# A finer wait, earlier operands and four more groups in a seven-product expert layer

### What is the reference?

```python
g = jnp.einsum('bsd,edf->ebsf', h, Wg)          # h: 64 x 64 x 256, Wg, Wu: 8 x 256 x 1024, fp32
u = jnp.einsum('bsd,edf->ebsf', h, Wu)
expert_outs = jnp.einsum('ebsf,efd->ebsd', silu(g) * u, Wd)     # Wd: 8 x 1024 x 256
expert_output = jnp.einsum('be,ebsd->bsd', gating_probs, expert_outs)
shared = jnp.einsum('bsf,fd->bsd', silu(h @ Sg) * (h @ Su), Sd)
sg = shared_gate_prob[:, :, None]
return x + (1.0 - sg) * expert_output + sg * shared
```

### Which lines change?

FIRST goes from 8 to 4, so the four groups of the second expert (g = 4 to 7) take seven down products too, for which the second expert also gets the task s = -1, which loads and splits the four sums of down weights that P5, P6, P7 and P3 use, from `d`. Its tasks are numbered accordingly. PREP_LATER gives the three units of a task singly. P2 waits for the copy of P1 (p1_taken) where it waited for the sum of P1 and P5 (p15_added). On ScalarE the rounding of HT4 goes from f = 3 to f = 2, behind that of HT3. On VectorE add_p15 goes behind add_u2, the rest of HT2 goes ahead of add_u1, and the rest of HT4 goes ahead of that of HB22. The store of token operands goes from f = 2 to f = 5.

```diff
--- before.py
+++ after.py
@@ -72,7 +72,7 @@
     NU = NG * NF
     LAG = 2
 
-    FIRST, END = 2 * NP, NG - 1
+    FIRST, END = NP, NG - 1
 
     def seven(m):
 
@@ -204,13 +204,13 @@
 
         def task(k):
 
-            if k < 2 * NF:
-                return divmod(k, NF)
-            e, i = divmod(k - 2 * NF, NF + 1)
-            return e + 2, i - 1
+            if k < NF:
+                return 0, k
+            e, i = divmod(k - NF, NF + 1)
+            return e + 1, i - 1
 
         def task_of(e, s):
-            return e * NF + s if e < 2 else 2 * NF + (e - 2) * (NF + 1) + s + 1
+            return s if e == 0 else NF + (e - 1) * (NF + 1) + s + 1
 
         NK = task_of(NE, -1)
 
@@ -253,16 +253,15 @@
 
 
 
-        PREP_FIRST = ((0, 1, 2), (3, 4, 5), (6, 7, 8), (8, 9, 10), (11, 12, 13), (14, 15, 16), (16, 17, 18), (19, 20, 21))
-        PREP_LATER = (0, 4, 6, 8, 12, 14, 16, 20, 22)
+        PREP_FIRST = ((0, 1, 2), (3, 4, 5), (6, 7, 8), (8, 9, 10), (11, 12, 13), (14, 15, 16), (16, 17, 18), (19, 20, 21),
+                      (22, 22, 23))
+        PREP_LATER = ((0, 0, 0), (4, 4, 5), (6, 6, 7), (8, 8, 8), (12, 12, 13), (14, 14, 15), (16, 16, 16), (20, 20, 21),
+                      (22, 22, 23))
 
         def prep_units(k):
             e, s = task(k)
             base = (e - 1) * NP * NF + NF
-            if e == 1:
-                return [base + r for r in PREP_FIRST[s]]
-            r = base + PREP_LATER[s + 1]
-            return [r, r, r + 1]
+            return [base + r for r in (PREP_FIRST if e == 1 else PREP_LATER)[s + 1]]
 
         prepared = {}
         for k in range(NF, NK):
@@ -355,8 +354,8 @@
             def scratch_free(e, s):
 
                 if s < 0:
-                    if e > 2:
-                        sp.wait_ge(ds_landed, 16 * (e - 2))
+                    if e > 1:
+                        sp.wait_ge(ds_landed, 16 * (e - 1))
                 elif e > 1:
                     n = ((e - 1) * NP - 1) * NF + s
                     sp.wait_ge(gu_landed[n % 4], 16 * ((n - NF) // 4 + 1))
@@ -425,7 +424,7 @@
                     load_raw(k)
                 if 1 <= g < NP - 1 and f == 0:
                     load_whole(g + 1)
-                if 1 <= g < NP and f == 2:
+                if 1 <= g < NP and f == 5:
                     store_x(g)
                 if n < NF:
                     store_gu(n)
@@ -440,8 +439,7 @@
                 if m >= 0 and m // NF % NP == NP - 1 and m // NF // NP + 1 < NE:
                     e = m // NF // NP + 1
                     if m % NF == 2:
-                        if e > 1:
-                            load_ds(e)
+                        load_ds(e)
                         load_dn(e, 0)
                         load_dn(e, 1)
                     if m % NF >= 2:
@@ -519,7 +517,7 @@
                 o, a, raw = DOWN[p]
                 pe.wait_ge(olo_done[o], j + 1)
                 if raw is None:
-                    pe.wait_ge(ds_landed, 16 * (g // NP - 1))
+                    pe.wait_ge(ds_landed, 16 * (g // NP))
                     hi, lo = (ds_w[:, i, a * P:(a + 1) * P] for i in range(2))
                 else:
                     s, b = raw
@@ -529,8 +527,9 @@
                     bank_wait(0, g)
                 elif p == 5:
                     bank_wait(1, g)
-                elif p in (2, 6):
-
+                elif p == 2:
+                    pe.wait_ge(p1_taken, j + 1)
+                elif p == 6:
                     pe.wait_ge(p15_added, j + 1)
                 elif p == 3:
                     pe.wait_ge(p156_taken, j + 1)
@@ -779,7 +778,6 @@
                 if third:
                     round_operand(HT2, g)
                 if fourth:
-                    round_operand(HT4, g)
                     round_h(0, m)
                 if f == 1 and g > COPIED:
                     copy_sums(0, g - 1)
@@ -796,6 +794,7 @@
                         round_operand(HB21, g)
                     if third:
                         round_operand(HT3, g)
+                        round_operand(HT4, g)
                     if fourth:
                         act.wait_ge(p5_taken, g - FIRST + 1)
                         nc.scalar.copy(C22, total[:]).then_inc(total_copied, 1)
@@ -1028,8 +1027,8 @@
                     sum_h(HT2, g)
                     sum_h(HT4, g)
                     rest_operand(HB21, g)
-                    add_p15(g)
                 if fourth:
+                    rest_operand(HT4, g)
                     rest_operand(HB22, g)
                     add_total(g)
                 add_u2(n)
@@ -1039,8 +1038,10 @@
                     weight_sums(1)
                     lo_raws_first(1)
                     lo_sums(1)
+                if third:
+                    add_p15(g)
+                    rest_operand(HT2, g)
                 if fourth:
-                    rest_operand(HT4, g)
                     rest_h(0, m)
                     add_u1(n)
                     multiply(0, n)
@@ -1054,7 +1055,6 @@
                         rest_h(1, m)
                     multiply(0, n)
                     if third:
-                        rest_operand(HT2, g)
                         rest_operand(HT3, g)
                     multiply(1, n)
                 elif n < NU - 1:
```

### What did one profiled run look like?

The page is one execution under the profiler, slowest core; times in us unless marked ns, Lnnn a source line. Parts: engine busy times, 40 slices in busy tenths (PEclk is TensorE's granted clock), DMA queues, the critical chain, the costliest instruction groups (busy, mean ns, idle before and its releaser), DMA issues.

```text
span 2202.2 us, 29844 instructions
## 1 busy us (share of the span) xinstructions
PE 2171.7 (99%) x9447; PEld 1768.1 (80%) x9447; DVE 1645.5 (75%) x2693; ACT 1342.0 (61%) x2438; POOL 0.2 (0%) x4
## 2 busy tenths in 40 slices
PE   9999999999999999999999999999999999999999
PEld 7888788888777888878777877888777877788887
DVE  8877466767778777776787778776877778776667
ACT  6656555655666666665666666665666566665554
POOL 0000000000000000000000000000000000000000
PEclk9999999999999999999999999999999999999999
DMA  8888956797687866787778867786678767785542
GB/s 307 314 308 286 371 188 242 299 350 268 239 324 297 323 246 242 275 310 273 259 285 333 307 239 282 280 311 249 236 303 326 285 250 301 302 329 224 203 173 108
DMA packets 147146, 608.05 MB, mean 276 GB/s; under 512 B 11504, under 2 KB 27888, under 8 KB 134128
## 3 DMA queue, kind: packets, MB, share of 16 engines
q1 hardware_dynamic: 146848, 605.63, 74.0%
q10 hardware_dynamic: 144, 0.52, 0.1%
HBM read 467.17 MB, written 141.03 MB: 276 GB/s over the span
## 4 chain that ended last, share of the span: by engine, by line
PE 89%; DVE 6%; issue 2%; ACT 1%; DMA 1%; DVEq 0%; SPq 0%; ACTq 0%
PE gu_ps L482 19%; PE gu_ps L484 19%; PE gu_ps L483 19%; PE down_ps L493 9%; PE down_ps L494 9%; PE down_ps L495 9%; PE down_ps L540 2%; PE down_ps L541 1%; PE down_ps L542 1%; DVE hsum L812 1%; DVE hop L812 1%; DMA w_scratch<-split 1%; DVE u L979 1%; DVE h L987 1%; DVE split L812 1%
## 5 line engine op out<-in xcount | busy, mean ns | idle before, releaser
L482 PE MATMUL gu_ps<-xop,gu_w 128*128 128x512 f32 x2016 | 786.7, 390 | 6.9 <-ACT gu_ps L748 2.9
L484 PE MATMUL gu_ps<-xop,gu_w 128*128 128x512 f32 x2016 | 784.8, 389 | 0.0
L483 PE MATMUL gu_ps<-xop,gu_w 128*128 128x512 f32 x2016 | 784.8, 389 | 0.0
L973 DVE TENSOR_TENSOR u<-p_sb,gu_ps 128x512 f32<-128x512 f32 x288 | 197.5, 686 | 401.9 <-PE gu_ps L484 400.7
L987 DVE TENSOR_TENSOR h<-u,h 128x512 f32<-128x512 f32 x576 | 395.3, 688 | 94.9 <-ACT h L805 84.8
L482 PEld LDWEIGHTS gu_ps<-xop,gu_w 128*128 128x128 f32 x2016 | 378.4, 188 | 92.8 <-ACT gu_ps L748 5.6
L805 ACT ACTIVATE h<-gu_ps 128x512 f32<-128x512 f32 x288 | 172.1, 598 | 445.8 <-PE gu_ps L484 445.8
L484 PEld LDWEIGHTS gu_ps<-xop,gu_w 128*128 128x128 f32 x2016 | 378.4, 188 | 79.8
L483 PEld LDWEIGHTS gu_ps<-xop,gu_w 128*128 128x128 f32 x2016 | 378.5, 188 | 78.1
L812 DVE TENSOR_TENSOR hop<-h,hop 128x512 fp32r<-128x512 f32 x549 | 376.1, 685 | 27.5 <-ACT hop L686 26.8
L493 PE MATMUL down_ps<-hop,dn_w 128*128 128x512 f32 x936 | 364.3, 389 | 0.6 <-DVE hop L812 0.6
(11 more groups left out here) (62 smaller groups left out, 1328.8 us busy)
## 6 DMA issues: line engine op xcount, KB each, us to landing
gu_w<-w_scratch SPq DMA_DIRECT2D x280, 896.0 KB, 8.2
xop<-x_scratch SPq DMA_DIRECT2D x32, 3584.0 KB, 18.6
w_scratch<-split SPq DMA_DIRECT2D x128, 576.0 KB, 9.3
acc_scratch<-out_acc SPq DMA_DIRECT2D x32, 1024.0 KB, 10.1
out_acc<-acc_scratch SPq DMA_DIRECT2D x32, 1024.0 KB
stage<-w SPq DMA_DIRECT2D x72, 384.0 KB, 3.1
dn_w<-w_scratch SPq DMA_DIRECT2D x64, 256.0 KB, 8.6
x_scratch<-xop SPq DMA_DIRECT2D x4, 3584.0 KB, 15.6
```

The lines of the kernel that those rows point to most:

```text
L482: nc.tensor.matmul(out, gu_w[:, s, 0, c], xop[:, x, b, 0], start=first, stop=False, skip_group_check=True)
L483: nc.tensor.matmul(out, gu_w[:, s, 1, c], xop[:, x, b, 0], start=False, stop=False, skip_group_check=True)
L484: return nc.tensor.matmul(out, gu_w[:, s, 0, c], xop[:, x, b, 1], start=False, stop=True, skip_group_check=True)
L973: nc.vector.tensor_tensor(u2[:], p7_sb[:], gu_ps[:, BY, :], ALU.add).then_inc(u2_done, 1)
```

### How long did it take before?

| what | value |
|---|---|
| time, median of 3 runs | 2203.78 us (2203.37 to 2205.56) |
| the profiled execution: its own time, its span | 2203.95 us, 2202.2 us |
| PE busy | 2171.7 us (99%), 9447 matmuls |
| DVE busy | 1645.5 us (75%) |
| ACT busy | 1342.0 us (61%) |
| granted TensorE clock | 1.0 of full speed |
| DMA | 608.05 MB, mean 276 GB/s |
| chain that ended last | PE 89%, DVE 6%, issue 2%, ACT 1%, DMA 1% |

### Did it help?

The edit cost 3.4% of the run time.

The changed kernel takes 2280.49 us (median of 4 runs, 2278.07 to 2282.27) against 2204.63 us before in the same comparison: 1.0344 times as long, 95% interval 1.0326 to 1.0362. The profiled execution took 2278.07 us, its span is 2276.3 us, PE is busy 2184.2 us (96%) with 9435 matmuls, 12 fewer than before. The mean granted TensorE clock of the span is 0.981 of full speed where it was 1.0.

The account below looks back on a forecast made before the run. The prediction took TensorE to bound the kernel throughout. From 2203.8 us it took 37 for waits and 2.7 for fewer matmuls, and added 8 for later VectorE work: 2172 us, range 2165 to 2188.

Parts of the forecast that it names:

- Moves the preparation's rests out of the unit before: VectorE's rests of split weights, ahead of the P1 and P5 sums: moving them helps end P2's wait; no cost counted.
- The waits of P2, P6 and P4 nearly go: TensorE in seven-product groups: 1.7 us saved in 18 groups, 0.7 us in the other 9, 37 us.
- four more groups save 2.7 us: TensorE, four more groups with seven products: three matmuls fewer each, 12 x 0.226 = 2.7 us saved.
- The sum of P1 and P5 and the rest of HT2 ahead of add_u1: VectorE order: h2, HB22's rounding and the bank copy come later; 0.25 us allowed in 31 groups, 8 us lost.
- The later store and the ninth task cost nothing: Later store and second expert's ninth preparation task: they lie beside a full TensorE, no cost seen.
- The strongest way to not faster: Later HB22 on ScalarE holds up 31 groups by 1.3 us, 40 us, giving 2204 us; chance of within 0.2%: 0.05.

### Why was the prediction wrong?

The main cause of the 76 us: in two tasks of each of seven experts the change makes the rests of the split weights one unit, 7.5 us, after the rests of the task before, in the same buffer. The store that has to empty the buffer takes longer than that: in all 14 cases it was issued 2.5 us after VectorE began its rests and landed 9.8 to 12.2 us after that beginning, and VectorE had reached the next rests after 6.4 us. VectorE stops 14 times, 64.5 us, and HT1, ScalarE's copy and TensorE stop behind it; TensorE stands still 3.9 to 6.7 us each time and then loses 1.4 to 3.0 us more at half clock. (A third task of each expert is moved too, into the unit of its sums, but nine units after the rests before it; it never waits for a store.) With nothing but these rests put back a unit the kernel took 2176.45 us instead of 2280.49, and with nothing but this put into the kernel before it took 2286.93 instead of 2203.80. With these rests left where the change puts them, but those of the task before made a unit earlier, no store was waited for and the kernel took 2188.95. All three agree, so this cause is shown.

- *"Moves the preparation's rests out of the unit before", counted as pure gain.* This is the step that failed. It asked what the rests delay where they are taken from, P2's operands, and not what they wait for where they are put. It put the price of the new place at nothing, and it was 14 stops of VectorE, 64.5 us. The row to ask was on the page before (transfer, queue, count, KB each, median us from issue to landing):

```profile
w_scratch<-split SPq DMA_DIRECT2D x128, 576.0 KB, 9.3
```

  A unit is 33 matmuls of 0.227 us, 7.5 us. Two units held such a store: where the kernel before made rests two units apart, VectorE reached the second 13.8 us or more after it began the first, and waited for no store. One unit does not hold it. The old order of units 7 and 9, and 15 and 17, held two; 7 and 8, 15 and 16 hold one. The wait that couples them stands in the code, in `lo_sums`, ahead of the subtraction.
- *The waits of P2, P6 and P4 nearly go, 37 us, and four more groups save 2.7 us.* This was right. No wait of a seven-product matmul is left in the changed kernel, and a group without the stall runs 270 matmuls in 61 us where it ran 268 or 263. Counted in the traces by what a matmul starts more than 0.03 us later than 0.227 us behind the one before it, the seven-product matmuls lost 37 us in the kernel before and nothing in the changed one. With the rests put back most of this shows: the kernel takes 27.4 us less than before. The rests are in the second unit of the group again there, and P2 loses 3.6 us in all, waiting for the rest of HB21. So moving the rests of these two tasks was worth these 3.6 us of the 37; the finer wait and the new order brought the others.
- *The sum of P1 and P5 and the rest of HT2 ahead of add_u1 hold up the copy behind HB22 by 0.25 us in 31 groups, 8 us.* The size was wrong, and the way in which it was said to come. With the rests put back, the copy's short waits sum to 2.9 us, 0.4 us in 7 groups, one of each of seven experts, which are the groups that still make rests in their first unit.
- *The later store and the ninth task cost nothing.* Wrong by a few us. At 254 us TensorE waits 7.5 us, with the half clock behind it. ScalarE stood 9.2 us ahead of the last task of the second expert, until a store out of the buffer of split weights had landed, 17.1 us after its issue; the store of token operands, 3584 KB, had been issued 1 us ahead of it. With the store of token operands back in the third unit as well, the store out of the buffer took 8.7 us, the long stall split into smaller ones, and 2.3 us were won. The ninth task was in both kernels and was not tried by itself.
- *The strongest way to not faster: HB22's late rounding, 2204 us.* The copy and the engine were the right ones, the wait ahead of them was not: HT1's, in the second unit of the group and not the fourth, and a transfer behind it. A rival that looks only at the order of compute instructions could not find it, and its price, 1.3 us a group, held no half clock.

The sum can be done again with what the profiled executions show, counted by the starts of matmuls as above. Before took 2204.0 us. Minus 37 for the waits, minus 2.7 for 12 matmuls, plus 74 for the 14 stalls, plus 30 for the half clock behind them, plus 5 for the copy's short waits and plus 7 at 254 us (the half clock there included, the stalls that the kernel before had there taken off) is 2280; the changed kernel's profiled execution took 2278.07. With the rests put back the 104 us of stalls and half clock go and 3.6 us of P2 come: 2180, where 2177.56 was measured.

Why one stopped engine stops three is the order of work. VectorE's list of instructions goes strictly in turn: h2 of the unit was done at 390.2 us, HT1's sum could have started there, and it started at 395.96, behind the rests, 5.7 us later. The Trainium skill, page "TensorE: Matmul & The Clock Gate", section "Architectural detail: the array is 16× 32×32, not 1× 128×128", states that the queues of ScalarE and VectorE are strict first in, first out; the trace agrees, with those 5.7 us.

At the first of the 14 stalls the granted clock was 1.00 from 385 to 394 us and 0.53 over the 5 us behind the stall; the spacing of matmuls went from 0.227 to 0.427 us and fell back after 12 matmuls. The Trainium skill, the same page, section "Part 1: The HAM clock gate", gives the two levels as 1.2 and 2.4 GHz and 426.7 and 215.7 ns from start to start for back-to-back matmuls of 512 columns; the trace agrees at the lower level and shows 227 ns, not 215.7, at the upper one. No run shows where the 11 ns come from; here every matmul has a weight load of its own.

### What carries over to other kernels?

Before work that refills a buffer is moved earlier, put two numbers side by side: the time from the beginning of one refill to that of the next in the new order, and the time from the beginning of a refill until the transfer that empties the buffer has landed, the wait for its place in the issuing queue included; here 6.4 us stood against 9.8 to 12.2. When an engine runs its list in turn, price such a wait by what stands behind it on that engine, and follow it to the engine that bounds the kernel. A stall of the matmul engine costs more than its length where the clock falls: here 2.2 us in the mean on top of stalls of 5.1 us.

### What did the runs show of the hardware that was not expected?

Half clock came with a single stall in a stream of matmuls that had had no stall over 1 us for 60 us before it: after each of the 15 long stalls of the changed kernel, 3.9 to 7.5 us, the granted clock of the next 5 to 13 us was 0.53 to 0.84. The stalls of 1.5 us at 234 and 251 us, in the kernel with the rests and the store of token operands both put back, left it at 1.00 (TensorE's stretch, columns as above):

```profile
225.00:254.00 29.00, 24.78 (x107) 1.00 0.99 376
```
